# Reordering the softmax of two batches and two groups of weight loads in a cross-attention and mixture-of-experts kernel

**Profile.** The page is one execution under the profiler, slowest core; times in us unless marked ns, Lnnn a source line. Parts: engine busy times, 40 slices in busy tenths (PEclk is TensorE's granted clock), DMA queues, the critical chain, the costliest instruction groups (busy, mean ns, idle before and its releaser), DMA issues.

```text
span 50.8 us, 1445 instructions
## 1 busy us (share of the span) xinstructions
PE 43.4 (85%) x445; PEld 40.4 (80%) x445; DVE 33.5 (66%) x177; ACT 23.1 (45%) x83; POOL 32.9 (65%) x76
## 2 busy tenths in 40 slices
PE   1999999996799999979799999999999999994000
PEld 1998789984798998959687998999999999972000
DVE  1007946999389799699985979787584886472000
ACT  0075655797699899400033256146146146400000
POOL 3781598927405982765777777777777777677610
PEclk9999999999999999999999999999999999999965
DMA  0398359999999999600676222767766671111110
GB/s 0 81 364 196 33 147 403 330 304 347 387 343 290 306 343 383 221 34 13 198 133 193 56 56 56 263 145 256 232 211 244 174 266 53 52 48 48 40 49 13
DMA packets 9848, 9.29 MB, mean 183 GB/s; under 512 B 1972, under 2 KB 7103, under 8 KB 9837
## 3 DMA queue, kind: packets, MB, share of 16 engines
q1 hardware_dynamic: 8312, 7.09, 45.4%
q0 software_dynamic: 640, 1.23, 9.4%
q10 hardware_dynamic: 885, 0.84, 4.9%
HBM read 6.29 MB, written 1.22 MB: 148 GB/s over the span
## 4 chain that ended last, share of the span: by engine, by line
DMA 26%; PE 24%; DVE 16%; issue 12%; POOL 9%; ACT 2%; POOLq 2%; DVEq 2%; ACTq 0%
DMA token_rows<-rows 12%; PE bank L1105 9%; DMA gat<-token_rows,src_row 8%; PE bank L1131 7%; DMA x_sb<-in_x 7%; POOL out L419 6%; DVE s_sb L631 3%; PE bank L1022 2%; DVE hT L847 2%; POOL rstd L340 2%; POOLq L62 2%; DVE nsmax L636 2%; DVE xs L837 2%; PE bank L1015 2%; DVE stats L606 2%
## 5 line engine op out<-in xcount | busy, mean ns | idle before, releaser
L419 POOL DMA_INDIRECT out<-y_sb,dst_row x10 | 9.9, 989 | 3.6 <-issue 2.6
L933 PE MATMUL bank<-ones_bf 128*128 128x128 bf16 x130 | 10.6, 239 | 1.1 <-DVE ones_bf L598 1.1
L414 POOL DMA_INDIRECT gat<-token_rows,src_row x9 | 9.0, 1004 | 3.4 <-issue 2.1
L933 PEld LDWEIGHTS bank<-ones_bf 128*128 128x128 bf16 x130 | 9.5, 109 | 1.3 <-DVE ones_bf L598 1.1
L540 ACT COPY xsT<-bank 128x128 f32<-128x128 f32 x10 | 2.7, 266 | 13.8 <-PE bank L1093 12.7
L1131 PE MATMUL bank<-w_sb,hT 128*128 128x128 f32 x56 | 7.9, 281 | 0.0
L1105 PE MATMUL bank<-xsT,w_sb 128*128 128x128 f32 x56 | 7.5, 277 | 0.1
L1131 PEld LDWEIGHTS bank<-w_sb,hT 128*128 128x128 f32 x56 | 6.9, 191 | 0.3
L1105 PEld LDWEIGHTS bank<-xsT,w_sb 128*128 128x128 f32 x56 | 6.8, 193 | 0.2 <-ACT xsT L540 0.2
L340 POOL TENSOR_TENSOR rstd<-varp,half 128x4 f32<-128x4 f32 x4 | 4.1, 1029 | 4.3 <-DVE varp L681 2.6
L847 DVE TENSOR_SCALAR hT<-bank,b1T 128x128 f32<-128x128 f32 x14 | 4.3, 345 | 2.5 <-PE bank L1105 2.5
(11 more groups left out here) (174 smaller groups left out, 86.0 us busy)
## 6 DMA issues: line engine op xcount, KB each, us to landing
w_sb<-in_L_ffn_w SPq DMA_DIRECT2D x9, 256.0 KB, 6.0
w_more<-w_sb SPq DMA_DIRECT2D x6, 256.0 KB, 2.9
w_sb<-in_L_ffn_w SPq DMA_DIRECT2D x1, 1024.0 KB, 8.2
w_sb<-in_L_ffn_w SPq DMA_DIRECT2D x1, 768.0 KB, 4.9
token_rows<-rows ACTq DMA_DIRECT2D x2, 276.0 KB, 5.6
x_sb<-in_x SPq DMA_DIRECT2D x2, 256.0 KB, 3.4
b_wide<-in_L_ffn_b SPq DMA_DIRECT2D x1, 512.0 KB, 8.4
b_more<-b_wide SPq DMA_DIRECT2D x3, 64.0 KB
```

The costliest lines, as they stand in the source:

```text
L414: pool.indirect_dma_start(gat[:, j, :], None, rows_dram, bass.IndirectOffsetOnAxis(src_row[:, j:j + 1], 0)).then_inc(gathered[j], 16)
L419: pool.indirect_dma_start(out_dram, bass.IndirectOffsetOnAxis(dst_row[:, j:j + 1], 0), y_sb[:, j, :], None, bounds_check=N - 1, oob_is_err ...
L933: pe.matmul(to[:, 0:P], ones_bf[:, :], ones_bf[:, :], start=True, stop=True)
```

**Timings so far.**

| item | value |
|---|---|
| three runs, median (range) | 52.9 us (52.72 to 53.96) |
| profiled execution, its own time | 52.62 us |
| span of the profile | 50.8 us |
| TensorE matmul busy | 43.4 us (85%) |
| VectorE busy | 33.5 us (66%) |
| GpSimd busy | 32.9 us (65%) |
| ScalarE busy | 23.1 us (45%) |
| last scatter issued by GpSimd | 47.43 us |
| 9 gathers and 10 scatters on GpSimd | 9.0 and 9.9 us |

**Task.**

```python
x = x + attention(layernorm(x), context)        # one head, 77 keys, width 128
z = layernorm(x)
scores = softmax(z @ gate_w + gate_b)           # 8 experts, the best 2 chosen
for i in range(8):
    wi = dispatch[:, i:i + 1]                   # the chosen experts' scores, else 0
    y = relu(z * wi @ w1[i] + b1[i]) @ w2[i] + b2[i]
    out = where(wi > 0, y, out)
x = x + out
```

**Change tried.** The maxima of the last pair, (1,1), move behind the first batch's inverse sums, scaled probabilities and the values; its exponentials move behind the evictions of the first batch's turned pairs. Scaling and turning go by pairs instead of batches, and the last pair's inverse sums and scaling stand between the statistics of the first two pairs. ScalarE's copies of rows, the first batch's store and the spreads are interleaved with the evictions. The broadcast load of `b2_wide` (512 KB) moves from the end of the expert loads to behind the store of the rows; the loads of expert 0 (two of 256 KB) move from there to behind the first gather. In SyncE's program they then also stand behind the wait for `table_ready` and just ahead of the copies.

```diff
@@ SyncE
-            sp.dma_start(b2_wide[:, :, :], ...).then_inc(b2_loaded, 16)
-
             sp.wait_ge(rows_stored, 16 * B)
-            sp.dma_start(w1_sb[:, 0], w1[0]).then_inc(expert0_loaded, 16)
-            sp.dma_start(w2_sb[:, 0], w2[0].rearrange("(c p) d -> p c d", p=P)).then_inc(expert0_loaded, 16)
+            sp.dma_start(b2_wide[:, :, :], ...).then_inc(b2_loaded, 16)
             sp.wait_ge(table_ready, 1)
             tiles = sp.value_load(table[0:1, T:T + 1], min_val=T, max_val=J)
...
             sp.wait_ge(experts_loaded, 16 * (2 + S))
-            sp.wait_ge(expert0_loaded, 32)
             sp.wait_ge(b2_loaded, 16)
             sp.wait_ge(b1T_ready, 1)
+
             sp.wait_ge(gathered[1], 16)
+            sp.dma_start(w1_sb[:, 0], w1[0]).then_inc(expert0_loaded, 16)
+            sp.dma_start(w2_sb[:, 0], w2[0].rearrange("(c p) d -> p c d", p=P)).then_inc(expert0_loaded, 16)
+            sp.wait_ge(expert0_loaded, 32)
             copy_expert(0)
@@ ScalarE
+            exp_scores(0, 0)
             act.activation(vT[:, :, :], ...).then_inc(vT_ready, 1)
-            for b in range(B):
-                for h in range(I // 2):
-                    exp_scores(b, h)
-            for h in range(I // 2):
-                evict_pairs(0, h, pT, pT_bank, SKV + E, pT_ps, pT_ready)
+            exp_scores(0, 1)
+            exp_scores(1, 0)
+            evict_pairs(0, 0, pT, pT_bank, SKV + E, pT_ps, pT_ready)
+            evict_pairs(0, 1, pT, pT_bank, SKV + E, pT_ps, pT_ready)
+            exp_scores(1, 1)
+            evict_pairs(1, 0, pT, pT_bank, SKV + E, pT_ps, pT_ready)
+            keep_rows(0)
             spread_slots(0)
-            for h in range(I // 2):
-                evict_pairs(1, h, pT, pT_bank, SKV + E, pT_ps, pT_ready)
...
+            evict_pairs(1, 1, pT, pT_bank, SKV + E, pT_ps, pT_ready)
+            keep_rows(1)
+            spread_slots(1)
+            store_rows(0)
+            keep_rows(2)
+            spread_slots(2)
+            keep_rows(3)
+            store_rows(1)
+            spread_slots(3)
@@ VectorE
-            maxima(1, 1, final_scores(1, 3))
-            softmax(0)
+            final_scores(1, 3)
+            settled(inverse_sums(0, range(0, I // 2)))
+            normalize(0, 0)
+            normalize(0, 1)
...
             dve.tensor_tensor(v_sb[0:SKV, :, :], ...).then_inc(v_ready, 1)
-            softmax(1)
+            maxima(1, 1)
+            settled(inverse_sums(1, range(0, 1)))
+            normalize(1, 0)
...
-            for k in range(2):
-                first_stats(k)
-                second_stats(k)
-                means_at = pair_mean(k)
+            first_stats(0)
+            second_stats(0)
+            last_at = inverse_sums(1, range(1, 2))
+            pair_mean(0)
+            settled(last_at)
+            normalize(1, 1)
+            first_stats(1)
+            second_stats(1)
+            batch_variance(0, pair_mean(1))
             first_stats(2)
-            batch_variance(0, means_at)
             second_stats(2)
@@ TensorE
-            transpose_p(0)
+            transpose_p(0, 0)
+            transpose_p(0, 1)
             pe.wait_ge(v_ready, 1)
             attend_pair(0, 0)
-            transpose_p(1)
+            transpose_p(1, 0)
             attend_pair(0, 1)
             attend_pair(1, 0)
+            transpose_p(1, 1)
             attend_pair(1, 1)
```

**Outcome.** Change in run time: +2.1%.

| | before | after |
|---|---|---|
| median of six runs (range) | 52.66 us (52.01 to 53.96) | 53.57 us (53.28 to 54.14) |
| ratio, 95% interval | | 1.0206 (1.0126 to 1.0286) |
| profiled execution, its own time | 52.62 us | 53.43 us |
| span | 50.8 us | 51.6 us |
| VectorE busy | 33.5 us | 34.0 us |

What follows compares the result with a forecast made beforehand. Bounds after the scores: VectorE's attention chain, the stored rows' landing that releases the gathers, then TensorE and GpSimd. Gains ahead are mostly given back by late copies; the last scatter keeps 0.5: 52.9 less 0.5, 52.4 us, range 51.5 to 53.6.

Steps and rivals of the forecast that it cites:

- The attention chain: VectorE after the scores: the last pair's maxima, 0.31 us, leave the chain, so the router comes 0.4 us sooner, not more.
- The store: Second store of the rows, without the 512 KB broadcast ahead of it, lands 1.4 us sooner than 23.17.
- The gathers: Released by landed rows and by row numbers, ready 0.4 us earlier than 22.56; they gain about 1.0 us.
- TensorE's second tile: TensorE gains about 0.7 to 0.8 us, since its second tile waits for the first gather.
- The copies: Expert 0's loads between table and first copy cost 3.4 us less some 0.9; last copy lands at 45.1, not 42.6.
- a route to the slow side: Expert 0's loads land 1.5 us later than allowed; last tile waits 2.5 us; 53.9 us; slower by over 2%: 0.13.
- The sum's last step: At the end, the last scatter, before behind a full GpSimd queue, comes about 0.5 us sooner: 52.9 less 0.5, 52.4 us.

**Why the prediction was wrong.**

The forecast was 52.4 us, half a microsecond faster. The kernel took 53.57 against 52.66 us, slower by 2% (1.3 to 2.9). Two causes make it slower, and the larger one is the copies of expert weights. The profiled executions are compared from VectorE's first final score of the attention stage on; the last scatter comes 0.71 us later by that count (39.81 against 39.10).

First, expert 0's loads now stand between the table of experts and the copies, so the first copy goes out at 34.68 instead of 30.95 us and the last tile waits for the third expert's. This costs 0.52 us: from the second layer of the third-last tile, TensorE's last work ahead of that wait, to the last scatter it takes 5.82 us instead of 5.30. The same stretch took 5.30 us in all four variants in which no matmul waited for a copy, and 5.79 and 5.85 us in the two others in which the loads stood behind the table. Second, the new order of the softmax delivers the row numbers 0.56 us later (14.62 against 14.06). Of this 0.19 us is left at that third-last tile, since the first gather landed faster. With the loads put ahead of the wait for the table, the rest of the change kept, the kernel took 53.08 us and its last scatter came 0.35 us later than before instead of 0.71: the 0.52 us were gone, but VectorE waited 0.62 us for the third gather, issued just ahead of the loads, and TensorE was 0.35 us late instead of 0.19. These splits come from one trace of each kernel. The remaining 0.13 us of the 0.84 us between the two profiled ends is the later first score of that execution.

**The attention chain, forecast 0.4 us shorter: wrong; the router came 0.56 us later.** The prediction took the 0.31 us of the last pair's maxima off the chain and let VectorE's total set the rest. The maxima did move, and the first pair's product began 0.43 us sooner after the first score (12.79 less 8.46 against 13.09 less 8.33). But the stage ends with the last pair. Its turns now stand in TensorE's program behind the products of the pairs before it, so turn, eviction and product are one more round from TensorE to ScalarE and back, and VectorE waits 0.55 us ahead of the last statistics (timeline after the change):

```profile
14.74 0.39 PE L1044 MATMUL bank<-ident,pn_sb 128*85 128x128 f32 x2
...
15.16 0.37 ACT L458 COPY pT<-bank 85x256 f32<-85x256 f32 x1 [0.41 <-PE bank L1044]
...
15.58 0.73 PE L1050 MATMUL bank<-v_sb,pT 85*128 85x136 f32 x4 [0.46 <-ACT pT L458]
...
16.35 0.30 DVE L691 BATCH_NORM_STATS2 stats<-bank 128x6 f32<-128x128 f32 x1 [0.55 <-PE bank L1050]
```

The second batch's variance came 8.70 us after the first score instead of 8.34. Bringing the last pair's maxima, exponentials and scaling forward again did not help (8.91); bringing the turns and their eviction together as well gave 8.28. That run moved the turn and the eviction at once, and only the waits in the trace tell them apart.

**From the variance to the row numbers another 0.2 us was lost, which the prediction did not look at.** The ranks, from which the row numbers follow, are TensorE's, and stand in its program behind a fixed run: 40 filler matmuls, then eight products on parts of the rows with three fillers behind each, 4.6 us in all. Before the change this run already set the ranks: VectorE's choice of experts was ready at 20.10 us, and TensorE took it up at 20.33. So a shorter chain on VectorE alone could not have brought the router forward by 0.4 us; the run would have had to start sooner too. After the change the choice was ready at 20.60 us and taken up at 21.02. The run started late because the last attention product was late: the operation behind that product began 0.52 us later from the first score on (16.24 less 8.46 against 15.59 less 8.33). With the turns together it began sooner than before (7.05 against 7.26 from the first score), but TensorE then waited 0.30 us for ScalarE's first part of the rows, and the row numbers were still 0.25 us late. In the new order ScalarE's last spread stands behind the second store, which would explain that wait; no run moved the spread.

**The store, forecast 1.4 us sooner: right in size, on an estimate without a working. The gathers, forecast 1.0 us sooner: wrong; the first was issued 0.47 us later.** The rows landed 1.3 us sooner. The prediction had the first gather follow as soon as the rows had landed and the row numbers were ready, and so priced the wait for the rows at 0.6 us on top of the 0.4 us of the router. The trace of before does put a wait of 0.92 us down to the stored rows:

```profile
23.44 1.09 POOL L414 DMA_INDIRECT gat<-token_rows,src_row  x1 [0.92 <-DMA token_rows<-rows]
```

But in all seven other traces the gather was issued 0.78 or 0.79 us after the row numbers were ready, also where the rows had landed a microsecond before. Before the change it was 0.88 us. So the landing had cost 0.09 us, and the rest was another limit right behind it. With the old softmax and the new loads the first gather came 15.03 us after the first score, against 15.11; with the change, whose row numbers are late, it came at 15.58.

What that limit is stays open. VectorE's long operations were the obvious suspects: the Trainium skill, in "SBUF — State Buffer", section "SBUF: two separate sides", has a VectorE operation with two SBUF inputs, if it starts first, block a GpSimd operation that reads SBUF. With these operations moved behind short ones the time was the same 0.79 us, and the gather was issued while one of them ran, so no lock of that kind shows at its start. GpSimd's own preceding operation ended 0.82 to 0.83 us before the gather in those traces too, and the runs do not separate the two.

**TensorE's second tile, forecast to gain 0.3 us beyond the router: right in size, by luck.** TensorE took the home tile's rows (the first tile's, which need no gather) up 0.68 us later (25.77 against 25.09), but from the fourth tile on it was only 0.32 us late (30.81 against 30.49). The prediction had this come from a gather issued sooner. What gave it was a gather that took less time: it landed in 2.8 instead of 3.8 us, and VectorE no longer waited 0.82 us for it. In the four traces in which expert 0's loads are issued beside the first gather it took 3.3 to 5.0 us, in the four others 2.8 to 3.3; that the loads slow it is likely, but not shown alone.

**The copies: the mechanism was right, their start and cost were not.** The prediction had expert 0's loads land between the table and the copies, and the last copy land at 45.1 us. It was issued at 43.16 and landed 2.6 us later, at 45.8. The loads took 2.6 and 3.2 us where 2.9 was allowed; but the table was ready at 29.41 us, 0.14 later than before, where the prediction had it 0.9 sooner without a row for that figure. It also looked at the last copy alone, which the second layer needs; the last tile's first layer, ahead of it, already waited for its own copy until 43.76 us. The loss was named as a route to the slow side, at 53.9 us and by slower loads; the loads were not slow, and with no gain ahead of them the ordinary landing sufficed.

**The sum's last step, the last scatter 0.5 us sooner: wrong by the prediction's own figures.** A last copy that lands at 45.1 us puts the last tile's second layer, which had begun at 44.81, 0.3 us later than before, and not sooner. The prediction kept the gain because it read the last scatter as following a full GpSimd queue. But while the scatters before it follow one another at 1.3 to 1.4 us, the last came 1.71 us behind the one ahead of it, and waited for VectorE's result of the last tile (timeline before the change):

```profile
47.43 0.98 POOL L419 DMA_INDIRECT out<-y_sb,dst_row  x1 [0.73 <-DVE y_sb L860]
```

Before and after the change it was issued 0.79 us after that result was ready (46.64 and 47.48 us). So a delay of the last tile reached the end in full.

SyncE's rows show how such a delay hides. It needs 0.5 us to issue a copy and reads as idle or done afterwards, while the data are still on the way for 2.4 us; the Trainium skill, "Perfetto Trace Analysis", section "Per-instruction lifecycle: what the profiler-reported window actually captures", says that a DMA instruction's window leaves the data movement out. The trace agrees: 0.48 us for the issue at 41.26, 2.46 us from there to the landing on the chain of waits.

**What to carry to other kernels.**

When work is split into halves and interleaved on several engines, count the rounds between engines that the last half goes through: a first half that starts 0.4 us sooner is worth nothing if the last one gets a round more. A wait is put down to the releaser that came last; before pricing its removal, look how far behind it the next limit stands (here 0.09 us). And a load moved later in an in-order queue inherits every wait that stands above its new place: look at the wait lines between the old place and the new one, and at the serial work behind it (here copies for three experts at about 3.3 us each). A gain in the middle counts at the end only if the last operation does not wait for something that lost time (here the last scatter for the last tile).

**What the runs showed that was not expected.**

- The first gather after a stretch of GpSimd arithmetic is issued 0.78 to 0.79 us after the row numbers (seven traces), later ones 0.30 us after the one before.
- From the second layer of the third-last tile to the last scatter it takes 5.30 us in each of the five traces in which no matmul waits for a copy, and 5.79 to 5.85 us in the three in which one does.
- Filler matmuls that stand in TensorE's program among useful ones set the time of the ranks: the choice of experts waited for that run 0.23 us before the change (20.10 to 20.33), 0.42 us after it (20.60 to 21.02), and 0.54 us with the last pair's turns and eviction put directly behind those of the pair before it (19.82 to 20.36).
- From the first final score to the second batch's variance the same order of the softmax repeats to 0.02 us from one execution to another (8.70 three times; 8.34, 8.36 and 8.35), while the first score itself comes at 8.10 to 8.67 us.
